# The attention stage with position pairs: order of the value products and of their eviction

## The diff under test

For "xl" too, `pv` now stands directly behind the scores, ahead of all projections and of `turned`; and on ScalarE `att` stands directly behind `exp`, ahead of all evictions. The instructions themselves, their number and their waits stay the same.

```diff
@@ ScalarE: turn of the stages with 64 features a head @@
-                        due_v = behind(s, b, before, i, LAG_V)
-                        if due_v and due_v[0].name != "xl":
+                        if due_v := behind(s, b, before, i, LAG_V):
                             att(*due_v)
-                            due_v = None
                         for job in jobs[:2]:
                             if not job[0].on_dve(job[2]) or job[2][0] == "C":
                                 evac(*job)
-                        if due_v:
-                            att(*due_v)
                         for job in jobs[2:]:
@@ TensorE: turn of the same stages @@
-                        due_v = behind(s, b, before, i, LAG_V)
-                        if due_v and due_v[0].name != "xl":
+                        if due_v := behind(s, b, before, i, LAG_V):
                             pv(*due_v, s is not None)
-                            due_v = None
                         for job in jobs[:1]:
                             project(*job)
                         if due_t := behind(s, b, before, i, LAG_T):
                             turned(*due_t)
                         for job in jobs[1:2]:
                             project(*job)
-                        if due_v:
-                            pv(*due_v, s is not None)
                         if due_o := behind(s, b, before, i, LAG_V + 1):
                             out(*due_o)
```

## The program it belongs to

```python
q = jnp.einsum('bqh,hnd->bqnd', content_stream, Wq)
k = jnp.einsum('bch,hnd->bcnd', context, Wk)
v = jnp.einsum('bch,hnd->bcnd', context, Wv)
r = jnp.einsum('brh,hnd->brnd', position_encoding, Wr)
ac = jnp.einsum('bqnd,bcnd->bnqc', q + content_bias, k)
bd = _rel_shift(jnp.einsum('bqnd,brnd->bnqr', q + position_bias, r), k.shape[1])
ef = jnp.einsum('bqnd,snd->bnqs', q + segment_bias, segment_encoding)
ef = jnp.where(segment_matrix[:, None], ef[..., 1:], ef[..., :1])
scores = (ac + bd + ef) / jnp.sqrt(jnp.float32(D)) - NEG * content_mask
probs = jax.nn.softmax(scores, axis=-1)
attn = jnp.einsum('bnqc,bcnd->bqnd', probs, v)
attn_out = jnp.einsum('bqnd,hnd->bqh', attn, Wo)
```

## Baseline

| what | before |
|---|---|
| median of 3 runs | 1747.4 us (1746.45 to 1752.28) |
| the profiled execution's own time | 1757.93 us |
| its span | 1756.0 us |
| TensorE matmul busy | 1588.7 us (90%) |
| VectorE busy | 1026.8 us (58%) |
| ScalarE busy | 874.4 us (50%) |
| GpSimd busy | 670.8 us (38%) |

### Profiler output for the unedited kernel

The page is one execution under the profiler, slowest core; times in us unless marked ns, Lnnn a source line. Parts: engine busy times, 40 slices in busy tenths (PEclk is TensorE's granted clock), DMA queues, the critical chain, the costliest instruction groups (busy, mean ns, idle before and its releaser), DMA issues. The chain is left out here.

```text
span 1756.0 us, 44097 instructions
## 1 busy us (share of the span) xinstructions
PE 1588.7 (90%) x12588; PEld 1197.0 (68%) x12588; DVE 1026.8 (58%) x3504; ACT 874.4 (50%) x2722; POOL 670.8 (38%) x972
## 2 busy tenths in 40 slices
PE   6999999999999997779999889999999988988886
PEld 5777678877777685546666666667666766766664
DVE  2455655555555456766777455556555655567675
ACT  3455544444444423446666455555555553266663
POOL 1223222222222205545555355455554552134342
PEclk9899999999999998889999899999999999999997
DMA  8600023000000122000000254334433441000000
GB/s 241 94 0 0 0 31 124 4 6 9 9 9 9 75 78 67 1 13 22 15 24 18 68 150 119 100 110 122 128 97 105 118 120 32 10 16 15 19 12 22
DMA packets 74259, 97.19 MB, mean 55 GB/s; under 512 B 13520, under 2 KB 70454, under 8 KB 73910
## 3 DMA queue, kind: packets, MB, share of 16 engines
q1 hardware_dynamic: 74166, 96.00, 19.7%
HBM read 64.77 MB, written 31.21 MB: 55 GB/s over the span
## 5 line engine op out<-in xcount | busy, mean ns | idle before, releaser
L902 POOL TENSOR_SCALAR probs<-probs,rr 112x375 f32<-112x375 f32 (+1 forms) x384 | 201.9, 526 | 579.7 <-DVE rr L1554 576.4
L1176 ACT ACTIVATE probs<-biased,mx 112x375 f32<-112x375 f32 (+1 forms) x384 | 205.7, 536 | 413.7 <-DVE mx L1549 394.7
L1251 DVE COPY probs_T<-ps_turned 125x336 f32<-125x336 f32 (+1 forms) x384 | 163.1, 425 | 173.3 <-PE ps_turned L2014 168.3
L941 POOL TENSOR_SCALAR v<-v,rr 112x375 f32<-112x375 f32 x256 | 148.9, 600 | 213.2 <-DVE rr L1433 213.2
L1549 DVE CUSTOM_DVE_ANT_0 biased<-ps_four,w 112x375 f32<-112x375 f32 x256 | 138.7, 542 | 119.8 <-PE ps_four L2006 115.2
L1077 ACT ACTIVATE v<-w,mx 112x375 f32<-112x375 f32 x256 | 154.2, 607 | 98.6 <-DVE mx L1422 98.4
L867 POOL TENSOR_TENSOR bd_stage<-bd_stage,content_mask 112x486 f32<-112x486 f32 x128 | 168.4, 1336 | 81.3 <-DVE bd_stage L1355 81.2
L2014 PE MATMUL ps_turned<-ident,probs 112*125 112x112 f32 (+1 forms) x896 | 172.6, 286 | 14.7 <-ACT att_T L1011 11.1
L2014 PEld LDWEIGHTS ps_turned<-ident,probs 112*125 112x125 f32 (+1 forms) x896 | 124.7, 182 | 80.3 <-issue 43.5
L2006 PE MATMUL ps_four<-kT,qz 64*112 64x375 f32 (+1 forms) x768 | 143.9, 452 | 2.5 <-DVE mx L1549 2.5
L2033 PE MATMUL ps_turned<-probs_T,v 125*64 125x112 f32 (+1 forms) x1792 | 129.2, 271 | 14.3 <-DVE probs_T L1251 13.9
(11 more groups left out here) (242 smaller groups left out, 3786.5 us busy)
## 6 DMA issues: line engine op xcount, KB each, us to landing
skew_xl<-bd_stage SPq DMA_DIRECT2D x128, 212.6 KB, 2.6
w<-skew_xl SPq DMA_DIRECT2D x128, 164.1 KB, 2.6
ctx_in<-in_ctx SPq DMA_DIRECT2D x32, 375.0 KB
w<-skew_ca SPq DMA_DIRECT2D x7, 375.0 KB, 19.4
region_a<-in_L_xattn_ca_wkv SPq DMA_DIRECT2D x1, 2048.0 KB, 14.3
region_b<-in_L_xattn_ff_w SPq DMA_DIRECT2D x2, 1024.0 KB, 6.4
region_b<-in_L_xattn_W SPq DMA_DIRECT2D x2, 1024.0 KB, 6.4
region_b<-in_L_xattn_sa_wkv SPq DMA_DIRECT2D x2, 640.0 KB, 7.0
```

Of the source, the lines that this page charges most:

```text
L902: nc.gpsimd.tensor_scalar(pb[0:S, k, 0:s.NK], pb[0:S, k, 0:s.NK], rr[0:S, k:k + 1], 1.0, ALU.mult, ALU.mult).then_inc(sems["normed"], 1)
L941: nc.gpsimd.tensor_scalar(pb8[0:S, k, :], pb8[0:S, k, :], rr8[0:S, k:k + 1], 1.0, ALU.mult, ALU.mult).then_inc(sems["normed"], 1)
L1176: nc.scalar.activation(pb[0:S, k, 0:s.NK], tb[0:S, i % 2, 0:s.NK], ACT.Exp, bias=mx[0:S, k:k + 1], scale=-1.0, accum_out=rs[0:S, k:k + 1]) ...
L1251: return nc.vector.tensor_copy(out, in_)
```

## Forecast, written ahead of the run

It took TensorE, nearly always busy in this stage, as the bound; three delays of together 2.5 us a batch gave 17 us over seven batches, about 14 after absorption: 1761 us, 8 times in 10 between 1748 and 1769 us.

## On the chip

Slower: a run takes 1.7% more time than it did.

The kernel after the change takes 1781.26 us (median of 4 executions, 1772.64 to 1785.85), the one before in the same series 1749.84 us (4 executions, 1746.45 to 1755.8): ratio 1.0168 with a 95% interval of 1.0123 to 1.0212. It is slower, by 21 to 37 us; 14 us were forecast. All ratios here are those on record, taken over undisturbed executions alone (one of the ten with ScalarE's half alone was disturbed), and they differ by up to 0.5% from the quotient of the medians.

What follows compares the result with a forecast made beforehand.

Steps and rivals of the forecast that it cites:

- the new order costs where it opens gaps on TensorE: Whole stage: TensorE nearly always busy, so a new order pays only closing gaps, costs opening them; slower by over 0.3%: 0.68.
- Main cause, the later transposition: Every even step: the value product (0.73 us) moves ahead of the transposition, which comes about 0.73 us later.
- Step 6: TensorE already waits 0.26 us for VectorE's addition to x; the output product comes about 0.73 us later.
- Step 8: The value product needs the copy of probs_T, behind a context eviction on VectorE; TensorE stands still about 1.0 us.
- Step 12: Later segment term delays mask, DMA and eviction of position scores; a key projection waits for their bank, up to 0.73 us.
- Three places in a batch have no slack: Steps 6, 8 and 12 cannot take up the later transposition or earlier product: together 2.5 us a batch.
- Some to be absorbed in waits that exist anyway: Over seven batches: of another 17 us, some is absorbed in existing waits and about 14 us remain.
- The earlier eviction on ScalarE: Frees the PSUM bank for the next transposition sooner, but TensorE's true idle time there is small.
- The way to the other side: Delays vanish in the DMA wait ahead of step 13, earlier eviction closes odd-step gaps: 1743 us; over 0.3% faster: 0.14.

Runs made afterwards that it cites:

- ScalarE's half alone: Only the value product's eviction on ScalarE moved ahead of the other evictions, TensorE's order as in the kernel before; 1762.55 us (median of 10), ratio 1.004.

## Review

### Why the prediction was right in direction and wrong in size

The kernel got slower because the value product, moved to the front of its step on TensorE, makes the transposition of that step late; VectorE hands the delay on in its queue, and TensorE in the end waits for it in four places of a batch, and for the product's own input in a fifth. A batch is one turn of 16 steps; in the middle of the stage it took 61.29 us instead of 57.72.

- **That the new order costs where it opens gaps on TensorE:** right. The kernel got slower (ratio 1.0168), and with TensorE's order alone changed a batch took 61.42 us, as much as with both halves (61.29).
- **Main cause, the later transposition:** right as a mechanism. The transposition came 0.73 us later in steps 0 and 6, as forecast for every even step, but 0.92 us later in steps 2 and 12, where position scores stand between it and the product. With the transposition moved ahead of the product in even steps, and the product still ahead of all projections, a batch fell from 61.29 to 58.56 us and the kernel to 1755.38 us (ratio 1.0047). In that kernel the transposition also comes earlier than it did before the change, and 0.57 us of the 2.73 us are a gain beyond the kernel before.
- **Step 6, the output product waits for VectorE's addition to x, 0.73 us later:** right in kind, too large in size. The wait rose from 0.26 to 0.98 us, but TensorE also came to it earlier: the output product itself started 0.42 us later, and steps 6 to 7 took 0.41 us more. VectorE's copy of the transposed head moved by 0.66 us, and its two segment terms took 1.35 us instead of 1.62, where they no longer ran beside GpSimd's normalisation.
- **Step 8, the product waits for the copy of its probabilities:** forecast 1.0 us; the wait is 1.06 us, and with the change in step 8 alone steps 8 to 9 took 0.95 us more and no other steps but the unsteady 12 to 13 changed.
- **Step 12, later segment term, mask, DMA, eviction:** forecast up to 0.73 us; the mask started 0.84 us later, steps 12 to 13 took 0.79 us more, and TensorE now waits 0.93 to 1.13 us for the bank in the middle batches, at most 0.29 us before.
- **The step that failed: "Three places in a batch have no slack".** There are five. The same late transposition in step 0 holds VectorE's copy of the keys, and TensorE waits 0.93 instead of 0.20 us in step 1 (steps 0 to 1: 0.55 us more; not 0.73, as the segment terms ahead of the copy took 1.35 us instead of 1.52). That of step 2 costs nothing in its own step and comes out in step 5, where the wait for the evicted product rose from 0.44 to 1.21 us (steps 4 to 5: 0.89 us more). With the change in step 2 alone steps 4 to 5 took 0.88 us more, so the cause is step 2 and not the order of step 4. The three places foreseen sum to 2.15 us (forecast 2.5), the two that were missed to 1.44 us.
- **"Some to be absorbed in waits that exist anyway", 17 us cut to 14:** near in size, by luck. Seven batches with 2.15 us at the three places foreseen make 15 us, but what came back came mainly with shorter segment terms on VectorE, and not in waits. The two places left out add 7 x 1.44, another 10 us; together that is 25 us, inside the measured 21 to 37 us, where 14 were forecast. In the two traces the stage itself lost 30.4 us.
- **The earlier eviction on ScalarE was taken as harmless and of little use:** half right. On top of the moved product it changes nothing in a middle batch, but moved alone it makes a batch 59.15 us, 1.4 us more than before and 1.1 us more without the unsteady steps 12 to 13, since ScalarE then stands 0.67 us for the product with position scores ready behind it.
- **The way to the other side, 1743 us by earlier eviction closing gaps in odd steps:** it did not come. The gap in step 5 that the eviction ends grew, because the eviction stands behind an exponential that itself came later.

What remains open: how much of the loss in the stage's first and last batch is the change's and how much the clock's, and why steps 12 to 13 take some 1.2 us longer in single batches (the last section has what the traces show of it).

### What to carry to other kernels

To move work on a busy engine, ask what it is moved ahead of, and follow that consumer's in-order queue until an idle stretch takes the delay up; a wait can surface several steps later, under another engine's name. Count all places in a period, not only those where the chain of waits already passes, and take no discount for absorption that no idle row shows. Where executions scatter by as much as the effect, time a repeating stage from the trace by its own mark, here the starts of the scores.

### What the runs showed of the hardware

VectorE's segment terms slow down beside GpSimd. Two of them take 1.35 us where GpSimd is idle at their start (step 6 after), 1.62 us where its normalisation runs beside them (step 6 before), and 1.92 us (before) and 2.25 us (after) in step 3, where its additions run beside them too; the normalisation in step 3 took 1.00 us instead of 0.59. The Trainium skill names this in "GPSIMD Engine Reference", section "Key points": GpSimd shares its SBUF interfaces with VectorE and contends with instructions of two SBUF inputs. The trace agrees in direction; no run here changed that overlap alone.

One batch in five of the kernel before took 10.95 us in steps 12 to 13 instead of 9.71. In the 6 us around it (1352 to 1358 us) TensorE was busy for 4.28 us and its granted clock was 0.81, so part of that stretch ran at the lower of its two levels; in the 6 us ahead it was busy throughout at 1.00. Six middle batches of other kernels took 10.8 to 10.95 us there too: two with the change in step 8 alone, two with it in step 2 alone, two with ScalarE's half alone. In all seven TensorE had waited 1.7 us for the eviction of position scores, and in the 6 us behind that wait its granted clock was 0.72. In a batch of the kernel before that took 9.72 us, the same wait stands there, and the clock behind it was 1.00 (1297.7 to 1303.7 us). So the lower level marks the long batches; why it came after some of these waits and not after others is open.
